# Pair 0's second stage ahead of pair 1's attention: the first segments of a fusion model on one core

## The chip, the cores and the metric

The kernel runs on one core of a Trainium2 chip. Its time is the device time of one execution in microseconds, from launch to end. Lower is better.

## What is computed

A batch of 32 items passes through a small early-fusion model of width 128. Each item has 126 tokens: 49 image patches and 77 text tokens.

```python
h = tok(x, ...)                                   # patches @ W, spinor term, layernorm, W_out
h = concatenate([h, txt], axis=1)                 # 49 + 77 = 126 tokens
h = h + attention0(layernorm(h), ...)             # causal, 8 heads, latent q and kv, rope
h = h + moe(layernorm(h), expert_sel, keys, values)   # 32 experts, top 2, relu
h = h + attention1(layernorm(h), ...)             # 8 heads
# product-key memory: 8 heads, two halves of 128 keys, top 8 of each, top 8 of the 64 sums
w_down = w_down_embed[indices]                    # 16384 x 128 table
w_up = w_up_embed[indices]
v = gelu(einsum('nd,nhkd->nhk', q_tok, w_down)) * softmax(best_s)
h = h + einsum('nhk,nhkd->nd', v, w_up)
```

Every token fetches 64 rows (8 heads by 8) of the two tables, which lie side by side in `rows`.

## The kernel before

**Stages.** The items are worked on in 16 pairs. A pair passes through three stages. Stage a is the tokenizer and the first attention (pieces `a_x` to `a_out`). Stage b is the expert layer (`b_norm1`, `b_router`, 16 steps `b_mh`, `b_m`, `b_mv`), the second attention (`b_norm2` to `b_out`) and the key search (`b_qha`, `b_keys`, `b_best`). It ends in lists of row numbers, one for each of the two items (0 and 1); `b_spread0`, `b_spread1` bring them to GpSimd's layout, and `b_idx0` writes the list of item 0 for GpSimd. Stage e fetches and uses the rows in eight quarters of up to 16 gathers: `e_dots` (products with the query), `e_values` (weights, scaling by ScalarE) and `e_up` (sums by TensorE). The last quarter's pieces and the last sum have names with z and run in the next pass.

**Programs.** Each engine runs its own list of pieces, strictly in the order of a table, and semaphores join them. `SCHEDULE` is the order of the loop: one pass does stage e of pair p, stage b of pair p+1 and stage a of pair p+2. Ahead of the loop stand three segments without a loop: `SCHEDULE` with stage a of pair 0 alone; `START` with stage b of pair 0 and stage a of pair 1; and `SCHEDULE` with e of pair 0, b of pair 1, a of pair 2, called the first pass here.

**Rows.** GpSimd issues 123 indirect gathers for each pair (62 for item 0, 61 for item 1), of 128 rows each, into a ring of four slots. For item 0 it waits for `idx_ready0` from `b_idx0`. For quarter k it waits until `e_up` of quarter k-4 has emptied the slot, and until SyncE has moved the two rows beyond token 126 out of it (`move(pair, k)`).

**SyncE.** Some row numbers don't fit the gathers: SyncE fetches 128 of them for item 0 and 176 for item 1 singly (`fetch`, 16 at a time), between the moves; ScalarE fetches 80 more for item 1 (`e_fetch0` to `e_fetch9`). All this is one queue in the order written in `serve`. In front of `serve(0)` stand `load_patches` and `load_txt` of pairs 1 and 2. `load_txt(2)` waits for `h1_sb` of pair 1, which `a_out` of pair 1 signals:

```python
sp.wait_ge(h1_sb.sem, h1_sb.at(pair, 0))      # load_txt(pair)
...
for pair in (1, 2):
    load_patches(pair)
    load_txt(pair)
serve(0, 3, first=True)
```

`e_dots3b` is the second half of the last quarter of item 0. It uses rows from the moves and single fetches, so it waits for the moves of all four slots and all single fetches of item 0. In `serve` the fourth of these moves, `move(pair, 3)`, comes behind 12 batches of 16 fetches.

Of the kernel before, what the change touches and what calls it, by code (L numbers as in the profile page):

```python
# [129 lines left out]
START = {  # L130
    "pe": """
        a_x b_hnT1 a_cs b_logits a_ck b_mh0 a_enh b_mh1 b_mv1 b_mh2 b_mv2 a_xnT b_mh3 b_mv3 a_h0 b_mh4 b_mv4
        b_mh5 b_mv5 a_hnT b_mh6 b_mv6 a_down b_mh7 b_mv7 b_mh8 b_mv8 a_cT b_mh9 b_mv9 b_mh10 b_mv10 a_q b_mh11
        b_mv11 b_mh12 b_mv12 b_mh13 b_mv13 b_mh14 b_mv14 b_mh15 b_mv15 b_mv16 a_k a_v a_scoresa b_hnT2 a_scoresb
        b_q b_k a_pTa a_pTb b_v b_scoresa b_scoresb a_pva a_pvb b_pTa b_pTb b_pva b_pvb b_oT b_out a_oT b_hnT3
        b_qha b_qhb b_keys0a a_out b_keys1a b_spread0 b_spread1
    """.split(),
    "act": """
        b_hnT1 b_logits a_ck b_m0 b_m1 b_m2 a_xnT b_m3 b_m4 b_m5 b_m6 a_hnT b_m7 b_m8 a_cT b_m9 b_m10 b_m11
        b_m12 b_m13 b_m14 b_m15 a_v b_hnT2 b_q a_expsa b_k a_expsb a_pTa a_pTb b_v b_expsa b_expsb b_pTa b_pTb  # L140
        b_oT a_oT b_hnT3 b_qha b_qhb b_softmax0
    """.split(),
    "dve": """
        b_norm1 a_x a_cs b_router a_enh b_m1 b_m2 b_m3 a_h0 b_m4 b_m5 b_m6 a_down b_m7 b_m8 b_m9 b_m10 b_m11
        b_m12 b_m13 b_m14 a_q b_m15 b_m16 a_k b_norm2 a_mx1 a_mx2 b_mx1 b_mx2 a_pvb b_pvb b_out b_keys0a
        b_keys0b b_best0a b_best0b b_idx0 b_keys1a b_keys1b a_out b_best1a b_best1b b_kept1 b_sm1_0 b_sm2_0
    """.split(),
# [1618 lines left out]
```

## Time and profile before

| | us |
|---|---|
| median of 3 runs | 2649.18 |
| lowest and highest | 2645.31, 2650.01 |
| the profiled execution | 2644.01 |
| its span | 2642.2 |

| engine | busy us | share of the span |
|---|---|---|
| TensorE | 1741.9 | 66% |
| VectorE | 1864.7 | 71% |
| ScalarE | 1125.2 | 43% |
| GpSimd | 1861.2 | 70% |

The span reaches from the first instruction to the last. The profiled execution's own time is 1.8 us more, for what lies around the span. GpSimd's busy time is that of its gathers alone; the time between two of them is not counted as busy, so its 70% doesn't say how full its queue is. VectorE and TensorE run work of three pairs at once; a wait of one of them is seen in a timeline as the idle time ahead of an instruction, with what ended it.

### The profile page before, as it was taken

To read this page: it belongs to the slowest core of one execution; us is meant where nothing else is said; L and a number is where in the kernel's file an instruction comes from. 1 tells how busy PE (TensorE), PEld (TensorE's weight loads), DVE (VectorE), ACT (ScalarE), POOL (GpSimd) and SP (SyncE) were. 2 spreads that over 40 slices of the span, in tenths; PEclk is the share of its full clock that TensorE was granted. 3 is DMA by queue.
4 is the path that set the end of the run, shared out by engine and by line. 5 is a ranking of instruction groups with operands and counts; after the bars stand their busy time and mean duration, and the time that the engine had idled before them with its cause. 6 is when DMAs were issued, how large, how long until landed. Compare 5 with 4: busy or idle time off the path is not lost.

```text
span 2642.2 us, 58737 instructions
## 1 busy us (share of the span) xinstructions
PE 1741.9 (66%) x10784; PEld 1459.1 (55%) x10784; DVE 1864.7 (71%) x10734; ACT 1125.2 (43%) x3503; POOL 1861.2 (70%) x1972
## 2 busy tenths in 40 slices
PE   5948576684857668585867858586784858666212
PEld 4736565574646557464655647465574646555212
...
GB/s 129 2 46 114 108 118 111 118 111 117 111 110 119 110 117 111 117 112 111 118 110 117 111 118 112 110 118 110 118 111 118 110 110 113 110 112 111 111 110 100
DMA packets 132244, 287.29 MB, mean 109 GB/s; under 512 B 49508, under 2 KB 66084, under 8 KB 131620
## 3 DMA queue, kind: packets, MB, share of 16 engines
...
## 4 chain that ended last, share of the span: by engine, by line
POOL 46%; issue 22%; DVE 15%; PE 9%; SPq 4%; DMA 1%; ACT 1%; DVEq 0%; POOLq 0%; ACTq 0%
POOL s_ring L466 46%; PE ps L634 7%; SPq L534 3%; DVE s_h L1332 3%; DVE s_ring L1513 2%; DVE s_i L1373 2%; PE ps L919 1%; SPq L529 1%; DVE s_s L1362 1%; DMA s_ring<-rows,s_idx 1%; PE ps L770 1%; DVE s_bpos L1395 1%; DVE s_stats L1190 1%; PE ps L639 0%; DVE s_nmx L1270 0%
## 5 line engine op out<-in xcount | busy, mean ns | idle before, releaser
L466 POOL DMA_INDIRECT s_ring<-rows,s_idx x1968 | 1861.0, 946 | 771.3 <-issue 766.2
L1103 ACT ACTIVATE s_ring<-s_ring,s_val 126x128 f32<-126x128 f32 x1955 | 586.5, 395 | 304.8 <-issue 224.8
L1513 DVE CUSTOM_DVE_ANT_0 s_ring<-s_ring,ps 126x128 f32<-126x128 f32 x1955 | 423.3, 284 | 194.3 <-DMA s_ring<-rows,s_idx 135.8
L919 PE MATMUL ps<-s_w_tok,s_ring 126*128 126x126 f32 x1955 | 337.1, 341 | 193.9 <-ACT s_ring L1103 171.2
L919 PEld LDWEIGHTS ps<-s_w_tok,s_ring 126*128 126x128 f32 x1955 | 302.2, 183 | 216.7 <-ACT s_ring L1103 179.2
L634 PE MATMUL ps<-s_w_moe,s_hidT 128*126 128x128 f32 x2048 | 300.7, 294 | 79.8 <-DVEq L1338 77.3
L634 PEld LDWEIGHTS ps<-s_w_moe,s_hidT 128*126 128x126 f32 x2048 | 275.8, 203 | 123.1 <-issue 62.0
L1332 DVE SCALAR_TENSOR_TENSOR s_h<-ps,s_wmoe,s_h 126x128 f32<-126x128 f32 x1024 | 290.3, 344 | 54.0 <-DVE s_h L1332 33.1
L634 PE MATMUL ps<-s_hnTB,s_w_moe 128*128 128x252 f32 x1024 | 305.5, 427 | 0.0
L1057 ACT ACTIVATE s_hidT<-ps 128x504 f32<-128x504 f32 x256 | 147.6, 587 | 325.5 <-PE ps L634 325.3
L634 PEld LDWEIGHTS ps<-s_hnTB,s_w_moe 128*128 128x128 f32 x1024 | 202.0, 219 | 20.8 <-issue 3.1
L634 PE MATMUL ps<-s_w_pk,s_qhT 64*126 64x128 f32 x1024 | 98.6, 356 | 160.1 <-DVE s_i L1373 159.3
L634 PEld LDWEIGHTS ps<-s_w_pk,s_qhT 64*126 64x126 f32 x1024 | 86.2, 255 | 170.7 <-DVE s_i L1373 167.9
L634 PE MATMUL ps<-s_vA,s_probT 126*126 126x17 f32 x1024 | 166.5, 314 | 20.5 <-ACT s_probT L984 20.5
L634 PEld LDWEIGHTS ps<-s_vA,s_probT 126*126 126x126 f32 x1024 | 165.5, 259 | 24.3 <-issue 22.4
L1513 DVE DVE_READ_ACCUMULATOR2_ANT s_xd<- 126x1 f32 x2032 | 170.8, 84 | 0.0
L634 PE MATMUL ps<-s_idxf,s_w_tok 126*128 126x62 f32 (+1 forms) x64 | 21.9, 445 | 195.3 <-DVE s_tail L1435 195.3
L1094 ACT ACTIVATE s_gt<-s_gu 126x16 f32<-126x16 f32 x127 | 28.1, 221 | 286.8 <-DVE s_gu L1525 281.2
L1022 ACT ACTIVATE s_prob<-ps,s_nmx 126x126 f32<-126x126 f32 x512 | 137.1, 416 | 25.3 <-DVE s_nmx L1270 24.8
L1373 DVE FIND_INDEX8 s_i<-s_s,ps 126x8 uint32<-126x128 f32 x512 | 136.7, 291 | 0.0
L634 PEld LDWEIGHTS ps<-s_idxf,s_w_tok 126*128 126x128 f32 x64 | 16.0, 311 | 206.0 <-DVE s_tail L1435 206.0
L770 PE MATMUL ps<-s_w_tok,s_prob 126*126 126x126 f32 x512 | 97.0, 337 | 24.9 <-ACT s_prob L1022 23.6
...
## 6 DMA issues: line engine op xcount, KB each, us to landing
...
s_ring<-rows,s_idx POOLq DMA_INDIRECT x1968
...
```

What stands on the lines that cost most here:

```text
L466: pool.indirect_dma_start(ring[:, k % SLOTS, r, :], None, rows, bass.IndirectOffsetOnAxis(ap=idx[:, k // HQ, col:col + 1], axis=0),).then_ ...
L534: sp.dma_start(place_of(j, at + i).bitcast(U8), row_bytes[:, bass.ds(row, ROW_BYTES)]).then_inc(fetched[j][i % 2].sem, 16)
L634: return pe.matmul(out_, lhsT, rhs, start=start, stop=stop)
L770: last = pe.transpose(ps[0:S, b, h * S:(h + 1) * S], prob[:, b * HB + h, :], ident[0:S, 0:S])
L919: last = pe.matmul(ps[0:D, 7, j * S:(j + 1) * S], row_of(k, r)[:, D:2 * D], ident[0:S, 0:S], start=k % HQ == 0 and r == 0, stop=k % HQ == ...
L1022: last = act.activation(prob[:, g, :], ps[0:S, g // HB, (g % HB) * S:(g % HB + 1) * S], ACT.Exp, bias=nmx[n][:, g:g + 1])
L1057: act.activation(hidT[:, n % 2, :, :, :].rearrange("p e j s -> p (e j s)"), bank(HID_BANKS[n % 2], 128, EG * 2 * S), ACT.Relu).then_inc(hi ...
L1094: act.activation(gt[:, k % 2, :], gu[:, k % 2, :], ACT.Tanh).then_inc(gt_sb.sem, 1)
L1103: last = act.activation(row, row, ACT.Copy, scale=val[:, k % 2, r:r + 1])
L1332: dve.scalar_tensor_tensor(h1[:, j, :], ps[0:S, m % 2, col:col + D], wmoe[:, j, e:e + 1], h1[:, j, :], ALU.mult, ALU.add).then_inc(c.sem, 1)
L1373: last = dve.max_index(i8[:, j, h, half, :], s8[:, j, h, half, :], scores)
L1513: dve.tensor_tensor_reduce(out=row, in0=row, in1=qcur[:, k // HQ, :], scale=1.0, scalar=0.0, op0=ALU.mult, op1=ALU.add, accum_out=xd[:, b, ...
```

## The change

Three things change. `START` has a new order: stage b of pair 0 runs with only the front of stage a of pair 1 in it, and pair 1's attention comes late, much of it behind `b_idx0`. The first pass gets an order of its own, `FIRST`, with ScalarE's ten fetches at new places. Three waits are added or adapted for buffers that are now used the other way round. Of the tables one line each stands here.

```diff
 START = {
     "pe": """
...
-        b_qha b_qhb b_keys0a a_out b_keys1a b_spread0 b_spread1
+        b_pTb b_pva b_pvb b_oT b_out b_hnT3 b_qha a_down b_qhb b_keys0a b_keys1a a_cT a_q b_spread0 a_k a_v
+        a_scoresa a_scoresb a_pTa a_pTb b_spread1 a_pva a_pvb a_oT a_out
...
+FIRST = {
+    "dve": """
...
+        b_m13 e_values2a a_q b_m14 e_sm2_1 a_k b_m15 b_m16 b_norm2 a_mx1 a_mx2 e_dots3a e_dots3b b_mx1 b_mx2
...
@@ a_scores_a, TensorE
+                if isinstance(pair, int) and pair == 1:
+
+                    pe.wait_ge(sub_read.sem, sub_read.at(0, 4))
@@ TensorE's program
-            run(START["pe"], pieces(True), b=0, a=1)
-            run(SCHEDULE["pe"], pieces(True), e=0, b=1, a=2)
+            run(START["pe"], pieces(False), b=0, a=1)
+            run(FIRST["pe"], pieces(True), e=0, b=1, a=2)
@@ prob_transposes, ScalarE
+                elif n == 0 and pair == 1:
+
+                    act.wait_ge(rows_sb.sem, rows_sb.at(0, 1))
@@ ScalarE's program
-            run(START["act"], pieces(True), b=0, a=1)
-            run(SCHEDULE["act"], pieces(True), e=0, b=1, a=2)
+            run(START["act"], pieces(False), b=0, a=1)
+            run(FIRST["act"], pieces(True), e=0, b=1, a=2)
@@ rope, VectorE
-                if with_b:
-
-                    dve.wait_ge(score_mm[1].sem, score_mm[1].at(pair - 2, 1))
+                if with_b or (isinstance(pair, int) and pair == 1):
+
+                    dve.wait_ge(score_mm[1].sem, score_mm[1].at(pair - 2 if with_b else 0, 1))
@@ VectorE's program
-            chains(SCHEDULE["dve"], e=0, b=1, a=2)
+            chains(FIRST["dve"], e=0, b=1, a=2)
```

`pieces(False)` leaves out the waits of pair 0's second attention for pair 1's first one, which now comes behind it. The programs of SyncE and GpSimd are unchanged.

First place: VectorE in `START`, from `b_idx0` of pair 0 (`s_idx`). `s_h<-s_h,ps` alone, of 126x256, is `a_out` of pair 1. Before:

```order
L1472 CAST s_idx<-ps 128x62
L1362 MAX s_s<-ps 126x8 x16
L1373 MAX_INDEX s_i<-s_s,ps 126x8 x16
L1287 TENSOR_TENSOR s_h<-s_h,ps 126x256
L1381 COPY ps<-s_s 126x64
L1384 TENSOR_TENSOR s_sums<-s_s,ps 126x512
L1390 MAX s_best<-s_sums 126x8 x8
L1395 MAX_INDEX s_bpos<-s_best,s_sums 126x8 x8
```

After, further on in the same segment, from the last step of item 1's list (`s_idxf`) to the first of the next segment:

```order
L1460 SCALAR_TENSOR_TENSOR s_idxf<-s_picked 126x64
L1468 TENSOR_SCALAR s_tail<-s_w_pk,s_idxf 126x61
L1471 TENSOR_SCALAR s_singles_idx<-s_idxf 126x3
L1310 RECIPROCAL s_rden<-ps 126x16
L1312 TENSOR_TENSOR s_o<-ps,s_rden 126x256
L1477 TENSOR_TENSOR s_ez<-s_best 126x64
L1486 TENSOR_REDUCE s_esum<-s_ez 126x8
L1488 RECIPROCAL s_esum<-s_esum 126x8
L1490 TENSOR_TENSOR s_wnext<-s_ez,s_esum 126x64
L1512 CAST s_idx_next<-ps 128x61
L1320 TENSOR_TENSOR s_h<-s_h,ps 126x256
L1223 BN_STATS s_stats<-s_h 126x6 x2
```

`a_out` stood behind 32 searches of the key scores (`s_s`, `s_i`); now it is the last piece of the segment, behind the weighted values of pair 1 (`s_rden`, `s_o`), and `b_norm1` of pair 1 (`BN_STATS`) follows at once.

Second place: TensorE in `START`, from the query projections of pair 0's key search (`s_hnTB,s_w_pk`) to the spread of its first list (`s_idxf`). Before:

```order
L634 MATMUL ps<-s_hnTB,s_w_pk 128x252 x8
L634 MATMUL ps<-s_w_pk,s_qhT 126x128 x16
L634 MATMUL ps<-s_w_at,s_oT 126x128 x2
L634 MATMUL ps<-s_w_pk,s_qhT 126x128 x16
L634 MATMUL ps<-s_idxf,s_w_tok 128x62
L634 MATMUL ps<-s_tail,s_w_pk 128x62
```

After:

```order
L661 MATMUL ps<-s_hnTB,s_w_pk 128x252 x4
L661 MATMUL ps<-s_w_at,s_hnTA 126x149 x2
L661 MATMUL ps<-s_hnTB,s_w_pk 128x252 x4
L661 MATMUL ps<-s_w_pk,s_qhT 126x128 x32
L732 MATMUL ps<-s_w_tok,s_cn 64x126
L733 MATMUL ps<-s_w_tok,s_cn 85x126
L732 MATMUL ps<-s_w_tok,s_cn 64x126
L733 MATMUL ps<-s_w_tok,s_cn 85x126
L661 MATMUL ps<-s_cqT,s_w_at 128x252 x2
L661 MATMUL ps<-s_idxf,s_w_tok 128x62
L661 MATMUL ps<-s_tail,s_w_pk 128x62
```

`a_down` (`s_hnTA`) now stands between the two halves of the projections, and `a_cT` (`s_cn`) and `a_q` (`s_cqT`) stand between the key scores and the spread.

Third place: VectorE in the first pass, at the end of `e_dots3b` (products with a single row and a moved row, then `s_ga`, `s_gb`, `s_gu`). Before:

```order
L1513 ISA s_single_rows,s_xd<-s_single_rows,ps 126x128
L1513 ISA s_xd 126x1
L1513 ISA s_moved_rows,s_xd<-s_moved_rows,ps 126x128
L1513 ISA s_xd 126x1
L1520 TENSOR_TENSOR s_ga<-s_xd 126x16
L1522 TENSOR_SCALAR s_gb<-s_ga 126x16
L1525 TENSOR_TENSOR s_gu<-s_gb,s_xd 126x16
L1277 RECIPROCAL s_rden<-ps 126x16
L1279 TENSOR_TENSOR s_o<-ps,s_rden 126x256
L1533 SCALAR_TENSOR_TENSOR s_gv<-s_gt,s_xd 126x16
```

After:

```order
L1546 ISA s_single_rows,s_xd<-s_single_rows,ps 126x128
L1546 ISA s_xd 126x1
L1546 ISA s_moved_rows,s_xd<-s_moved_rows,ps 126x128
L1546 ISA s_xd 126x1
L1553 TENSOR_TENSOR s_ga<-s_xd 126x16
L1555 TENSOR_SCALAR s_gb<-s_ga 126x16
L1558 TENSOR_TENSOR s_gu<-s_gb,s_xd 126x16
L1303 TENSOR_REDUCE s_nmx<-ps 126x8 x2
```

The maxima of pair 1's second attention (`s_nmx`) stood ahead of `e_dots3b` and stand behind it now; what followed it before was the division of the weighted values (`s_rden`, `s_o`) and `e_values3a`.

## Rows read from the trace of the kernel before

**Rows 1.** The page, part 4: the chain that ended last, shares by engine.

```profile
POOL 46%; issue 22%; DVE 15%; PE 9%; SPq 4%; DMA 1%; ACT 1%; DVEq 0%; POOLq 0%; ACTq 0%
```

**Rows 2.** Tile s_ring on GpSimd, whole run: count, ns min/median/max, first and last start.

```profile
L466 POOL DMA_INDIRECT s_ring<-rows,s_idx x1968: 942/946/1081, 169.5 to 2631.8; - x197
```

**Rows 3.** Windows: PE, PEld, DVE, ACT, POOL busy (instructions), PEclk, DMA share, GB/s.

```profile
50.00:55.00 5.00, 5.00 (x26) 5.00 (x24) 0.00 (x0) 1.51 (x4) 0.00 (x0) 0.50 0.00 0
...
75.00:80.00 5.00, 5.00 (x34) 3.98 (x32) 3.26 (x12) 1.61 (x3) 0.00 (x0) 1.00 0.01 3
...
500.00:1000.00 500.00, 350.30 (x2206) 293.79 (x2205) 380.64 (x2175) 224.79 (x694) 378.07 (x400) 0.78 0.40 114
```

**Rows 4.** Timeline, GpSimd: start, length, instruction, idle before it.

```profile
289.71 0.94 POOL L466 DMA_INDIRECT s_ring<-rows,s_idx  x1 [2.41 <-PE ps L919]
```

**Rows 5.** Waits of SyncE queue, 0 to 200 us: total, times, longest.

```profile
SPq L484 <- DVE s_h L1287: 164.9, 2, 111.8
```

**Rows 6.** Timeline, SyncE queue, 174 to 274 us.

```profile
176.21 0.32 SPq L484 DMA_DIRECT2D s_h<-txt  x1
...
248.59 17.78 SPq L534 DMA_DIRECT2D s_single_rows<-rows  x48
...
266.56 1.67 SPq L501 DMA_DIRECT2D s_moved_rows<-s_ring  x2
```

**Rows 7.** Timeline, VectorE, pair 1 from its second maxima to its index write.

```profile
259.85 2.32 DVE L1270 TENSOR_REDUCE s_nmx<-ps 126x8 f32<-126x1008 f32 x2 [1.65 <-PE ps L634]
...
269.99 0.29 DVE L1513 CUSTOM_DVE_ANT_0 s_ring<-s_ring,ps 126x128 f32<-126x128 f32 x1 [7.81 <-DMA s_moved_rows<-s_ring]
...
272.32 0.17 DVE L1525 TENSOR_TENSOR s_gu<-s_gb,s_xd 126x16 f32<-126x16 f32 x1
...
280.38 0.26 DVE L1277 RECIPROCAL s_rden<-ps 126x16 f32<-126x16 f32 x1 [6.97 <-PE ps L634]
...
322.19 0.22 DVE L1472 CAST s_idx<-ps 128x62 uint32<-128x62 f32 x1
```

**Rows 8.** Timeline, VectorE, pair 0 alone in its first stage.

```profile
25.57 0.67 DVE L1190 BATCH_NORM_STATS2 s_stats<-ps 126x6 f32<-126x64 f32 x4 [2.66 <-PE ps L634]
...
28.43 1.14 DVE L1210 TENSOR_SCALAR s_cn<-ps,s_mv,s_rs 126x64 f32<-126x64 f32 x4
...
44.15 2.32 DVE L1270 TENSOR_REDUCE s_nmx<-ps 126x8 f32<-126x1008 f32 x2 [5.03 <-PE ps L634]
...
60.61 0.42 DVE L1287 TENSOR_TENSOR s_h<-s_h,ps 126x256 f32<-126x256 f32 x1 [2.46 <-PE ps L634]
```

**Rows 9.** Timeline, TensorE, first segments.

```profile
50.54 6.85 PE L634 MATMUL ps<-s_vA,s_probT 126*126 126x17 f32 x32
...
86.25 0.74 PE L634 MATMUL ps<-s_w_at,s_hnTA 128*126 128x149 f32 x4
...
100.51 1.02 PE L634 MATMUL ps<-s_hnTB,s_w_moe 128*128 128x252 f32 x4
...
102.24 1.02 PE L634 MATMUL ps<-s_hnTB,s_w_moe 128*128 128x252 f32 x4
...
122.93 4.04 PE L634 MATMUL ps<-s_vA,s_probT 126*126 126x17 f32 x32
```

**Rows 10.** Timeline, VectorE, pair 0 in its second and key stages.

```profile
109.28 0.48 DVE L1190 BATCH_NORM_STATS2 s_stats<-s_h 126x6 f32<-126x128 f32 x2
...
123.06 2.32 DVE L1270 TENSOR_REDUCE s_nmx<-ps 126x8 f32<-126x1008 f32 x2 [7.14 <-PE ps L634]
...
133.88 0.26 DVE L1277 RECIPROCAL s_rden<-ps 126x16 f32<-126x16 f32 x1 [6.16 <-PE ps L634]
...
149.98 3.27 DVE L1362 MAX8 s_s<-ps 126x8 f32<-126x128 f32 x16 [7.62 <-PE ps L634]
...
167.97 0.22 DVE L1472 CAST s_idx<-ps 128x62 uint32<-128x62 f32 x1 [1.13 <-PE ps L634]
...
187.78 0.49 DVE L1190 BATCH_NORM_STATS2 s_stats<-s_h 126x6 f32<-126x128 f32 x2
```

More of the change, by code:

```diff
@@ L131 @@
     "pe": """
[L132 to L135, printed above, removed]
-        b_qha b_qhb b_keys0a a_out b_keys1a b_spread0 b_spread1
+        a_x b_hnT1 a_cs b_logits b_mh0 a_ck b_mh1 b_mv1 b_mh2 b_mv2 a_enh b_mh3 b_mv3 b_mh4 a_xnT b_mv4 b_mh5
@@ L137 @@
+        b_mv5 b_mh6 b_mv6 b_mh7 b_mv7 b_mh8 b_mv8 b_mh9 b_mv9 a_h0 b_mh10 b_mv10 b_mh11 b_mv11 b_mh12 b_mv12
+        b_mh13 b_mv13 b_mh14 b_mv14 b_mh15 b_mv15 b_mv16 a_hnT b_hnT2 b_q b_k b_v b_scoresa b_scoresb b_pTa
+        b_pTb b_pva b_pvb b_oT b_out b_hnT3 b_qha a_down b_qhb b_keys0a b_keys1a a_cT a_q b_spread0 a_k a_v
+        a_scoresa a_scoresb a_pTa a_pTb b_spread1 a_pva a_pvb a_oT a_out
     """.split(),
     "act": """
-        b_hnT1 b_logits a_ck b_m0 b_m1 b_m2 a_xnT b_m3 b_m4 b_m5 b_m6 a_hnT b_m7 b_m8 a_cT b_m9 b_m10 b_m11
@@ L140 @@
-        b_m12 b_m13 b_m14 b_m15 a_v b_hnT2 b_q a_expsa b_k a_expsb a_pTa a_pTb b_v b_expsa b_expsb b_pTa b_pTb
-        b_oT a_oT b_hnT3 b_qha b_qhb b_softmax0
+        b_hnT1 b_logits a_ck b_m0 b_m1 b_m2 b_m3 b_m4 a_xnT b_m5 b_m6 b_m7 b_m8 b_m9 b_m10 b_m11 b_m12 b_m13
+        b_m14 b_m15 b_hnT2 b_q a_hnT b_k b_v b_expsa b_expsb b_pTa b_pTb b_oT b_hnT3 b_qha b_qhb a_cT a_v
+        a_expsa a_expsb a_pTa a_pTb a_oT b_softmax0
     """.split(),
     "dve": """
-        b_norm1 a_x a_cs b_router a_enh b_m1 b_m2 b_m3 a_h0 b_m4 b_m5 b_m6 a_down b_m7 b_m8 b_m9 b_m10 b_m11
@@ L145 @@
-        b_m12 b_m13 b_m14 a_q b_m15 b_m16 a_k b_norm2 a_mx1 a_mx2 b_mx1 b_mx2 a_pvb b_pvb b_out b_keys0a
-        b_keys0b b_best0a b_best0b b_idx0 b_keys1a b_keys1b a_out b_best1a b_best1b b_kept1 b_sm1_0 b_sm2_0
+        b_norm1 a_x a_cs b_router b_m1 b_m2 a_enh b_m3 b_m4 b_m5 b_m6 b_m7 b_m8 b_m9 a_h0 b_m10 b_m11 b_m12
+        b_m13 b_m14 b_m15 b_m16 b_norm2 b_mx1 b_mx2 b_pvb b_out a_down b_keys0a b_keys0b b_best0a b_best0b a_q
+        b_idx0 b_keys1a b_keys1b a_k b_best1a a_mx1 a_mx2 b_best1b a_pvb b_sm1_0 b_sm2_0 b_kept1 a_out
@@ new lines @@
+    """.split(),
+}
+FIRST = {
+    "pe": """
+        a_x b_hnT1 a_cs b_logits b_mh0 b_mh1 b_mv1 b_mh2 b_mv2 a_ck b_mh3 a_enh b_mv3 b_mh4 b_mv4 b_mh5 b_mv5
+        b_mh6 a_xnT b_mv6 a_h0 b_mh7 b_mv7 b_mh8 b_mv8 b_mh9 b_mv9 e_up0a b_mh10 b_mv10 b_mh11 b_mv11 b_mh12
+        a_hnT b_mv12 a_down b_mh13 e_up0b b_mv13 b_mh14 a_cT b_mv14 b_mh15 a_q b_mv15 a_k b_mv16 a_v e_up1a
+        a_scoresa a_scoresb b_hnT2 e_up1b b_q a_pTa a_pTb a_pva b_k e_up2a b_v b_scoresa b_scoresb a_pvb e_up2b
+        b_pTa b_pTb b_pva b_pvb b_oT b_out e_up3a e_up3b a_oT b_hnT3 e_back0 b_qha b_qhb b_keys0a b_keys1a
+        e_up4a e_up4b b_spread0 a_out e_up5a e_up5b e_up6a e_up6b b_spread1
+    """.split(),
+    "act": """
+        b_hnT1 b_logits e_softmax1 b_m0 b_m1 a_ck b_m2 b_m3 b_m4 b_m5 a_xnT e_dots0b b_m6 b_m7 b_m8 e_values0a
+        e_values0b b_m9 b_m10 e_dots1b e_fetch0 b_m11 a_hnT e_dots2b b_m12 b_m13 e_fetch1 a_cT b_m14 b_m15
+        e_values1a e_values1b e_fetch2 a_v e_values2a e_values2b e_fetch3 b_hnT2 a_expsa a_expsb a_pTa a_pTb b_q
+        b_k e_fetch4 b_v e_fetch5 b_expsa b_expsb b_pTa e_dots3b b_pTb e_values3a e_dots4b b_oT e_values3b
+        e_back0 b_hnT3 b_qha b_qhb e_dots5b e_values4a e_fetch6 e_values4b e_values5a e_dots6b a_oT e_values5b
+        e_values6a e_fetch7 b_softmax0 e_values6b e_fetch8 e_fetch9
+    """.split(),
+    "dve": """
+        b_norm1 a_x e_idx1 e_sm1_1 e_take b_router b_m1 a_cs e_dots0a e_dots0b b_m2 b_m3 a_enh b_m4 e_dots1a
+        b_m5 e_dots1b b_m6 e_values0a b_m7 b_m8 a_h0 b_m9 b_m10 e_dots2a e_dots2b b_m11 a_down b_m12 e_values1a
+        b_m13 e_values2a a_q b_m14 e_sm2_1 a_k b_m15 b_m16 b_norm2 a_mx1 a_mx2 e_dots3a e_dots3b b_mx1 b_mx2
+        e_dots4a e_dots4b e_values3a a_pvb b_pvb e_values4a b_out e_dots5a e_dots5b e_sum0 e_values5a b_keys0a
+        b_keys0b b_best0a b_best0b e_dots6a b_idx0 e_dots6b b_sm1_0 b_keys1a e_values6a b_keys1b b_best1a
+        b_best1b a_out b_sm2_0 b_kept1
```

## The prediction

> **What bounds the kernel now.** The page first: in the chain that ended last GpSimd's gathers are the largest member by far, and "issue", the next, is mostly the gaps between them [rows 1]. There are 1968 of them. They go out from 169.5 to 2631.8 us, about 1.25 us apart (400 in 500 us) [rows 2, 3], which is 2460 of the 2462 us between them. The reader is to see a queue that never rests once it has begun. So the time has three parts: the start of the first gather, 1968 steps of 1.25 us, and every pause in them; the 10.4 us behind the last gather stay. There is one real pause, 2.41 us ahead of the 95th gather (its number 94), which waited for TensorE to empty a ring slot [rows 4]. From 289.71 us 29 more steps lead to pair 1's first gather at 289.71 + 29 x 1.25 = 326.0 us. Behind it there is no pause that a change in the first segments could fill, so the question is where pair 1's first gather will stand; the end moves with it one for one.
>
> Two chains lead there. One is the first gather plus 123 steps (153.8 us). The other begins in `a_out` of pair 1. SyncE's program has `load_txt(2)` ahead of `serve(0)`, and it waits for that `a_out`: 111.8 us in one wait [rows 5]. It gets on at 176.21. Only then does SyncE list and fetch pair 0's single rows. It is then busy without a rest, about 0.37 us for each fetch (48 in 17.78), to the copies of `move(0, 3)` at 266.56 [rows 6], and VectorE's `e_dots3b` has waited 7.81 us for just these [rows 7]. From there pair 1's second attention and key stage run to the index write `b_idx0` at 322.19 [rows 7], 3.8 us ahead of its gather. The clock matters for short steps: the granted clock is 0.50 in some stretches (1.2 GHz) and 1.00 in others (2.4 GHz) [rows 3].
>
> **The change, term by term.** SyncE's and GpSimd's programs stay as they are.
>
> Term 1, the first gather. In START pair 1's `a_down`, `a_q` and `a_k` leave pair 0's expert steps. `a_down` takes 25.57 to 29.57, 4.0 us [rows 8], the others 0.68 each; but the steps then go by TensorE, 1.73 us for each (100.51 to 102.24) [rows 9], so of 5.4 us I take 4.3 (between 3 and 5.4), and `b_norm2` moves from 109.28 to 105.0 [rows 10]. From it to `b_mx1` at 123.06 there are 13.8 us, 7.14 of them waiting while TensorE works on pair 1's scores, transposes and weighted values (4.04 us) [rows 9, 10]. Without that work I count 3.1 us of norm and 6.3 of transposes, q, k, v and scores at full clock: 9.4, which gives back 4.4. The 10.8 us to `b_pvb` (133.88) stay, or are 10.4 to 13.3 by the clock: the same 32 matmuls took 4.04 and 6.85 us [rows 9]. Between `b_out` and `b_keys0a` `a_down` comes in. Its matmuls (0.74 us [rows 9], twice that at the low clock) stand between the two halves of the query projections, and its 4.0 us on VectorE start behind them. The gap was 7.62 us [rows 10]; it becomes 8.3 to 10.7, and I add 2.3. `a_q` hides in the 1.13 us that VectorE waits ahead of `b_idx0` [rows 10]. Sum: 4.3 + 4.4 - 2.3 = 6.4 us earlier, so `b_idx0` at 161.6 and the first gather at 163.1 (bounds 159.5 and 166).
>
> Term 2, `a_out` of pair 1. Before, it ended 8 us behind `b_idx0`. Now most of the attention lies behind `b_idx0`: the keys and places of image 1 (7.8 us: from 167.97 to 176.2, less `a_out`'s own 0.4) and `a_k` make 8.5; then v, mask and scores 5.0, as for pair 0 alone (the idle of 5.03) [rows 8]; maxima to the end of `a_out` 16.9 (44.15 to 61.03 for pair 0 alone, its 32 matmuls at the low clock) [rows 8]; and `b_spread1`, which stands ahead of the weighted values on TensorE, waits for `b_best1b`, 1.3. Sum 31.7: `a_out` ends at 161.6 + 31.7 = 193.3. All at the full clock it is 187, with slower scores 196. Before it was 176.2, so SyncE begins 17.1 us later. Queued behind that wait are all of pair 0's single fetches and moves.
>
> Term 3, SyncE to `e_dots3b`: 269.99 - 176.21 = 93.8 us [rows 6, 7]. It holds no wait that could shrink except 3 us for the list to land, so it stays: 287.1. VectorE gets there early: before, it took 72 us from `b_norm1` (187.78) to `b_mx1` (259.85) [rows 7, 10], and now it begins right behind `a_out`.
>
> Term 4, `e_dots3b` to `b_idx0` of pair 1, 52.2 us before [rows 7]. FIRST has `e_dots3b` ahead of `b_mx1`, where the old order has it behind `b_mx2`. So the maxima, exponentials and weighted values of pair 1, which before used SyncE's delay, now stand behind it: 2.4 us of `e_dots3b` and 10.4 to 13.3 from the maxima to `b_pvb`, against 10.4 (269.99 to 280.38) before. That costs 2.4 to 5.3; I take 4.7, near the low clock, since VectorE waited 6.97 us for these 32 matmuls here too [rows 7]. In return `b_keys1a` (3.3 [rows 10]), `e_sum0` (0.3) and `e_dots6b` (2.4, as `e_dots3b` from 269.99 to 272.49 [rows 7]) leave the stretch ahead of `b_idx0`: 6.0 us back. The fewer products between `b_out` and `b_keys0a` give 0.3 more, since there the key stage waits for the projections anyway. Sum 52.2 + 4.7 - 6.3 = 50.6 (46.8 to 53.2). `b_idx0` stands at 287.1 + 50.6 = 337.7, the gather 1.5 behind at 339.2, against 326.0: 13.2 us later.
>
> What hides at no cost: the 123 gathers of pair 0 end their issue at 163.1 + 153.8 = 316.9, so 22 us of slack swallow any pause inside them (`e_up0b` or `e_up3b` may come some us too late for its slot). ScalarE's fetches lie in waits of that engine; with the slack gone they would cost what SyncE loses in waiting for their end before `enlist(1, 1)`.
>
> 13.2 us on the profiled execution's 2644.0 is 2657.2. That execution lies 5.2 below the median of the three runs, 2649.2 (2645.3 to 2650.0). On the median it is 2662.4; I predict 2662.
>
> One rule of the Trainium skill speaks against term 3: "DMA: Bandwidth & Descriptors", section "Issuing engines are not separate DMA queues", holds the sequencer's time to start a DMA to be usually small beside the DMA. By that SyncE would catch up within a few us and its late start would be harmless. The trace disagrees here: about 0.37 us of SyncE for each 1 KB fetch, and no rest in 90 us.
>
> **Rivals.** (A) Faster. SyncE's late start is harmless, because its list shrinks or `e_dots3b` can wait without holding the rest. Then only the gather chain counts: pair 1's first gather at 316.9 instead of 326.0, 9.1 us faster, about 2640. For it speaks that the turned order does bring the first gather forward; against it the 7.81 us wait, which exists already with SyncE 17 us earlier. It decides if `e_dots3b` could start before about 265. Chance 0.10.
> (B) Nothing measurable. All short steps of terms 1, 2 and 4 at the full clock, `a_out` at 187 and term 4 at 46.8: 187 + 93.8 + 46.8 + 1.5 = 329.1, 3.1 us later, about 2652. For it: 75 to 80 us had clock 1.00; against: 50 to 55 had 0.50 with TensorE wholly busy [rows 3], and TensorE idles much in these stretches. Chance 0.14 for all that ends within 5.3 us of before.
> (C) Slower still. The delay passes on to pair 2: `e_fetch7` to `e_fetch9` stand last in FIRST, SyncE waits for them before it lists image 1 of pair 1, and the next `e_dots3b` is later against its gathers. I count about 2 us of slack left there; if it is missed, up to 6 us more: about 2668. Chance 0.14.
> The forecast itself (5.3 to 18.5 us slower): 0.62.
>
> **How the numbers follow.** About 0.2% (5.3 us) is what a measurement of this kernel can tell from no change. Slower: the forecast and (C), 0.76. Same: (B), 0.14. Faster: (A), 0.10. The range leaves out (A) and the far ends: from 2649, near the low bound of the forecast with 2 to 3 us for the scatter of the runs, to 2672, high bound plus part of (C).
>
> **What would show it.** In the new profile: the first gather at 159 to 166 us; SyncE's `load_txt` wait ending at 187 to 196 instead of 176.2; `e_dots3b` waiting on DMA `s_moved_rows` for 10 us or more, near 287, followed directly by the maxima; GpSimd with one gap or two that sum to some 20 us before its 124th gather near 339, and even steps from there. I am wrong if the maxima of pair 1 are not held by that wait, if SyncE needs clearly less than 90 us from its first list to `move(0, 3)`, or if further pauses appear after pair 1.

## The result, and the profile after

| | median us | lowest to highest | executions |
|---|---|---|---|
| before | 2646.08 | 2642.86 to 2650.01 | 5 |
| changed | 2660.07 | 2657.36 to 2665.36 | 5 |

The changed kernel is slower: 1.0052 of the time before, 95% interval 1.0041 to 1.0063, about 14 us. 2662 was predicted, with 2649 to 2672 as the range. The profiled execution of the changed kernel is the longest of the five (2665.36 us, span 2663.6), so its extra is 21.4 us and not 14. A second profile of the same kernel, read below, has 14.2.

The chain that ended last, in the changed kernel, shares by engine ([rows 1] before):

```profile
POOL 37%; issue 21%; DVE 21%; PE 11%; SPq 6%; DMA 1%; ACT 1%; DVEq 1%; POOLq 0%; ACTq 0%
```

GpSimd lost 9 points of the chain, VectorE gained 6, TensorE 2 and SyncE's queue (SPq) 2: more of the path leads through the other engines. The gathers of the changed kernel, on GpSimd (count, ns min/median/max, first and last start; [rows 2] before):

```profile
L493 POOL DMA_INDIRECT s_ring<-rows,s_idx x1968: 941/947/1082, 167.2 to 2653.0; - x197
```

They begin 2.3 us earlier than before and end 21.2 later. The timeline of GpSimd, changed kernel, 300 to 440 us (start, length, instruction, idle before it), all idle times over 1 us ([rows 4] before):

```profile
316.89 0.94 POOL L493 DMA_INDIRECT s_ring<-rows,s_idx  x1 [11.99 <-PE ps L949]
...
341.53 0.94 POOL L493 DMA_INDIRECT s_ring<-rows,s_idx  x1 [8.67 <-issue]
...
421.49 0.95 POOL L493 DMA_INDIRECT s_ring<-rows,s_idx  x1 [2.58 <-PE ps L949]
```

The first idle time is a ring slot that `e_up3` of pair 0 had not emptied. The second is the wait for `b_idx0` of pair 1: its first gather stands at 341.53, where it stood at 326.0. The third is a slot of pair 1 (`e_up0`). Why `b_idx0` is late shows on two engines. SyncE's queue, changed kernel, 195 to 300 us ([rows 6] before):

```profile
197.91 0.32 SPq L511 DMA_DIRECT2D s_h<-txt  x1
...
202.74 12.21 SPq L561 DMA_DIRECT2D s_single_rows<-rows  x32
...
270.12 17.77 SPq L561 DMA_DIRECT2D s_single_rows<-rows  x48
...
288.08 1.67 SPq L528 DMA_DIRECT2D s_moved_rows<-s_ring  x2
```

and its waits to 360 us ([rows 5] before):

```profile
SPq L511 <- DVE s_h L1320: 133.1, 1, 133.1
```

SyncE waits for `a_out` of pair 1 until 197.9 instead of 176.2, and everything behind it is shifted by as much. VectorE, changed kernel, pair 1 from `e_dots3b` to its index write ([rows 7] before):

```profile
291.98 0.29 DVE L1546 CUSTOM_DVE_ANT_0 s_ring<-s_ring,ps 126x128 f32<-126x128 f32 x1 [26.88 <-DMA s_moved_rows<-s_ring]
294.28 2.31 DVE L1303 TENSOR_REDUCE s_nmx<-ps 126x8 f32<-126x1008 f32 x2
...
307.56 0.26 DVE L1310 RECIPROCAL s_rden<-ps 126x16 f32<-126x16 f32 x1 [5.73 <-PE ps L661]
...
340.16 0.22 DVE L1505 CAST s_idx<-ps 128x62 uint32<-128x62 f32 x1
```

The wait for the moved rows grew from 7.81 to 26.88 us, and the maxima (`s_nmx`) follow it at once.

### The profile page after: what moved, and what is told of

Read it like the earlier page. It is cut to its first block, busy times and chain, and to the rows that moved or that the text cites. A ratio compares the mean times of both kernels' runs of the same rounds, so it can differ in the third digit from the quotient of the medians.

```text
span 2663.6 us, 58739 instructions
## 1 busy us (share of the span) xinstructions
PE 1755.2 (66%) x10784; PEld 1469.2 (55%) x10784; DVE 1857.1 (70%) x10734; ACT 1126.2 (42%) x3503; POOL 1864.5 (70%) x1972
## 4 chain that ended last, share of the span: by engine, by line
POOL 37%; issue 21%; DVE 21%; PE 11%; SPq 6%; DMA 1%; ACT 1%; DVEq 1%; POOLq 0%; ACTq 0%
POOL s_ring L493 37%; PE ps L661 9%; SPq L561 4%; DVE s_h L1365 3%; DVE s_ring L1546 3%; DVE s_i L1406 3%; DVE s_s L1395 2%; SPq L556 1%; PE ps L949 1%; DVE s_bpos L1428 1%; DVE s_stats L1223 1%; PE ps L666 1%; DMA s_ring<-rows,s_idx 1%; DVE s_best L1423 1%; PE ps L800 1%
## 5 line engine op out<-in xcount | busy, mean ns | idle before, releaser
L661 PEld LDWEIGHTS ps<-s_vA,s_probT 126*126 126x126 f32 x1024 | 167.3, 261 | 17.6 <-issue 15.8
L1546 DVE DVE_READ_ACCUMULATOR2_ANT s_xd<- 126x1 f32 x2032 | 164.6, 81 | 0.0
```

Of the source, the lines that this page charges most:

```text
L661: return pe.matmul(out_, lhsT, rhs, start=start, stop=stop)
L1546: dve.tensor_tensor_reduce(out=row, in0=row, in1=qcur[:, k // HQ, :], scale=1.0, scalar=0.0, op0=ALU.mult, op1=ALU.add, accum_out=xd[:, b, ...
```

## The experiments

All were timed in turn with the kernel before on the same chip. "First", "pair 1" and "pair 2" are the starts of the first gather of pairs 0, 1 and 2 in the one profiled execution of each kernel.

| kernel | ratio to before | 95% | first | pair 1 | pair 2 |
|---|---|---|---|---|---|
| before | 1 | | 169.5 | 326.0 | 479.7 |
| changed | 1.0052 | 1.0041 to 1.0063 | 167.2 | 341.5 | 497.9 |
| e9: changed, again | 1.0045 | 1.0031 to 1.0059 | 165.0 | 337.1 | 493.5 |
| e1: changed, SyncE's loads later | 0.9991 | 0.9982 to 1.0000 | 164.6 | 323.1 | 479.7 |
| e2: before, same edit | 1.0023 | 1.0014 to 1.0032 | 170.5 | 335.3 | 489.2 |
| e3: before with FIRST | 0.9996 | 0.9987 to 1.0005 | 170.3 | 324.3 | 478.1 |
| e4: changed without FIRST | 1.0061 | 1.0047 to 1.0075 | 163.8 | 344.7 | 498.6 |
| e5: changed, maxima first | 1.0040 | 1.0026 to 1.0053 | 164.0 | 331.1 | 492.3 |
| e6: before, text behind the lists | 0.9989 | 0.9980 to 0.9998 | 171.5 | 326.0 | 479.8 |
| e7: e1 with q, k ahead | 1.0002 | 0.9993 to 1.0011 | 163.6 | 324.9 | 481.1 |
| e8: e1 with `a_down` late | 1.0013 | 1.0004 to 1.0022 | 165.8 | 332.4 | 488.8 |
| e10: changed, `move(0, 3)` ahead | 1.0035 | 1.0023 to 1.0047 | 167.3 | 326.1 | 495.1 |
| e11: e3 and e6 together | 0.9983 | 0.9974 to 0.9992 | 174.1 | 328.1 | 481.9 |
| e12: e1 with maxima first | 0.9988 | 0.9979 to 0.9997 | 164.0 | 322.4 | 478.9 |

**e1: is it SyncE's late start?** In the changed kernel `load_txt(2)` and `load_patches(3)` go behind batches 4 and 5 of pair 0's fetches.

```diff
-            for pair in (1, 2):
-                load_patches(pair)
-                load_txt(pair)
-            serve(0, 3, first=True)
+            load_patches(1)
+            load_txt(1)
+            load_patches(2)
+            serve(0, 3, 2, first=True)
...
                 fetches(pair, 0, (4, 5))
+                if first:
+                    load_txt(txt_of)
+                    load_patches(ahead)
                 move(pair, 1)
```

> The changed kernel, with SyncE's load_txt(2) and load_patches(3) moved from ahead of the first lists to behind the batches 4 and 5 of pair 0's single fetches. Theory 1 (SyncE's queue): the lists start at about 167 us instead of 198, e_dots3b waits no more and starts at about 265, where VectorE reaches it; pair 1's index write follows 48 us later at about 314, so pair 1's first gather goes out at 321 to 323, straight behind pair 0's last, instead of 341.5. Time about 2639 to 2643 us, ratio to before 0.997 to 0.999, some 20 us below the changed kernel. Theory 2 (VectorE itself is late, since b_norm1 of pair 1 starts only at 198, and SyncE's lateness is a bystander): no more than 5 us below the changed kernel, ratio 1.003 to 1.005.

Measured: 0.9991, just above the 0.997 to 0.999 that I had expected; the loss is gone, and with it the wait ahead of `e_dots3b`. SyncE's queue in this kernel, 160 to 262 us:

```profile
162.05 0.93 SPq L542 DMA_DIRECT2D s_singles<-s_singles_idx  x1
...
214.15 0.32 SPq L511 DMA_DIRECT2D s_h<-txt  x1
...
257.05 1.66 SPq L528 DMA_DIRECT2D s_moved_rows<-s_ring  x2
```

VectorE in the same kernel, `e_dots3b` and the maxima of pair 1:

```profile
264.38 0.28 DVE L1549 CUSTOM_DVE_ANT_0 s_ring<-s_ring,ps 126x128 f32<-126x128 f32 x1
...
272.05 2.32 DVE L1306 TENSOR_REDUCE s_nmx<-ps 126x8 f32<-126x1008 f32 x2 [5.14 <-issue]
```

The list is fetched at 162.05 instead of 198.35, `e_dots3b` starts at 264.38 without a wait, and pair 1's first gather comes at 323.1. What holds the maxima now is a wait of 5.14 us, which the profile calls issue here; in e8, with the same pieces in the same order, it is 5.25 us and put down to TensorE's scores. Pair 2's first gather is at 479.7, where the kernel before has it, 18.2 us ahead of the changed kernel's. So the late start of SyncE's queue is the cause of the loss against the kernel before.

The edit does more than undo the delay: SyncE starts 14.6 us earlier than in the kernel before, too. The fair partner is therefore e6 below, the old order with nearly the same edit: 0.9989 against 0.9991. With SyncE out of the way the turned order neither loses nor gains. Its first gather is some 6 us earlier, but `b_idx0` of pair 1 isn't: from the first gather to pair 2's it takes 315.1 us here and 308.3 in e6.

**e2: the same edit in the kernel before.**

> The kernel before, with the same move in SyncE's program and nothing else. Theory 1: SyncE starts its lists at about 168 instead of 176, the wait of 7.8 us ahead of e_dots3b goes, and with it the pause of 2.4 us ahead of the 95th gather; nothing else can come out of it, as GpSimd is full from there. 2 to 3 us faster, ratio 0.999. Theory 2: no change, the pause stays.

Measured: 1.0023, a miss, and one of the experiment. The old order has `a_h0` of pair 2 at 209 us, and it needs the text, which SyncE now loads at 216.67. VectorE in this kernel:

```profile
218.82 0.48 DVE L1193 BATCH_NORM_STATS2 s_stats<-s_h 126x6 f32<-126x128 f32 x2 [9.05 <-DMA s_h<-txt]
```

All behind it is late by this, `e_up0` of pair 0 too, and GpSimd stands 11.08 us ahead of its 63rd gather. The edit took one wait away and made another. With the new START and FIRST the norm of `a_h0` stands at 226.7 us or later (231.9 in e1, with the text loaded at 214.15), so e1 isn't hit.

**e3 and e4: the two halves of the change alone.** e3 is the kernel before with FIRST in the first pass; e4 is the changed kernel with SCHEDULE there.

```diff
-            run(SCHEDULE["pe"], pieces(True), e=0, b=1, a=2)
+            run(FIRST["pe"], pieces(True), e=0, b=1, a=2)
```

> The kernel before with the new order FIRST for the first pass alone; START as before. Theory 1: SyncE starts at 176.2 as before, so e_dots3b starts at 270 and pair 1's index write 48 us behind it, at 318, ahead of need; e_up2 comes earlier, so the pause ahead of the 95th gather goes and pair 1's first gather stands at 323.5. 2 to 3 us faster, ratio 0.999: the loss is START's alone. Theory 2 (the order FIRST, with the maxima behind e_dots3b, is what loses): 5 to 15 us slower, ratio 1.002 to 1.005.

> The changed kernel with the old order SCHEDULE in the first pass; the new START alone. Theory 1: SyncE starts at 198, e_dots3b at 292, pair 1's index write 52 us later at 344, its gather at 345.7, perhaps later where e_up2 holds the gathers too: 18 to 23 us slower than before, ratio 1.007 to 1.009. Theory 2: the loss goes with FIRST, ratio 0.998 to 1.000.

Measured: 0.9996 and 1.0061. FIRST alone is no change that these runs can tell, START alone is the whole loss (a little less than the 1.007 to 1.009 that I had expected). In e3 `a_out` is at 176.6 and `e_dots3b` at 271.4, and the pause ahead of the 95th gather is gone, as expected: pair 1's first gather comes 154.0 us behind the first one, 156.5 before. In e4 `a_out` is at 194.2, and on VectorE `e_dots3b` comes 94.8 us behind it:

```profile
289.02 0.29 DVE L1546 CUSTOM_DVE_ANT_0 s_ring<-s_ring,ps 126x128 f32<-126x128 f32 x1 [19.93 <-DMA s_moved_rows<-s_ring]
```

e4 also has two pauses inside pair 0's gathers, 14.24 us from one gather to the next ahead of the 63rd and 15.13 ahead of the 95th, for `e_up0` and `e_up2`. It is these two that set pair 1's first gather here: it follows pair 0's last one without a pause, at 344.7, while `b_idx0` was done 3.6 us before (341.1). The first is there because the first gather is 5.7 us earlier and `e_up0` 6.9 us later than before, as is `b_norm1` of pair 1, which starts right behind the late `a_out`. `e_up2` stands behind the weighted values, which wait for `e_dots3b`. So both come of the same late `a_out`, one through VectorE and one through SyncE. FIRST puts these sums earlier: in the changed kernel neither pause is there, only the one ahead of the 111th gather.

**e5: the order of the maxima and `e_dots3b`.**

```diff
-b_norm2 a_mx1 a_mx2 e_dots3a e_dots3b b_mx1 b_mx2
+b_norm2 a_mx1 a_mx2 e_dots3a b_mx1 b_mx2 e_dots3b
```

> The changed kernel with one edit: in FIRST VectorE takes the maxima of pair 1's second attention (b_mx1, b_mx2) ahead of e_dots3b, as the old order did. SyncE is as in the changed kernel, so e_dots3b should still wait to about 292 us. My theory (term 4): the exponentials and weighted values then lie inside SyncE's delay again; b_pvb follows e_dots3b after about 10 us instead of 15.6, and pair 1's first gather comes about 5 us earlier (336 to 337 instead of 341.5). Ratio to before 1.003 (1.002 to 1.004), against 1.0052 for the change. Rival (the delay of e_dots3b itself carries everything, by what stands behind it on ScalarE and TensorE, whatever VectorE's order): no change, 1.005.

Measured: 1.0040. VectorE in this kernel:

```profile
273.70 2.32 DVE L1303 TENSOR_REDUCE s_nmx<-ps 126x8 f32<-126x1008 f32 x2 [10.68 <-PE ps L661]
...
288.75 0.29 DVE L1546 CUSTOM_DVE_ANT_0 s_ring<-s_ring,ps 126x128 f32<-126x128 f32 x1 [12.73 <-DMA s_moved_rows<-s_ring]
...
295.95 0.25 DVE L1310 RECIPROCAL s_rden<-ps 126x16 f32<-126x16 f32 x1
```

Pair 1's first gather, at 331.1, is earlier than the 336 to 337 that I had expected. The weighted values (`s_rden`) come 7.2 us behind `e_dots3b` instead of 15.6, and wait for nothing. `e_dots3b` to `b_idx0` takes 41.0 us against 48.2: the term exists, and the order is worth 7 us while SyncE is late. But inside pair 1's gathers there are then steps of 5.73 us (for `e_up0`) and 4.09 (for `e_up2`), against one of 3.86 in e9, so of 6.0 us at pair 1 (331.1 against 337.1) 1.2 are left at pair 2.

**e6: the repaired edit in the kernel before.** `load_txt(2)` goes behind the two lists, so that it comes before `a_h0` needs it.

```diff
-            for pair in (1, 2):
-                load_patches(pair)
-                load_txt(pair)
-            serve(0, 3, first=True)
+            load_patches(1)
+            load_txt(1)
+            load_patches(2)
+            serve(0, 3, 2, first=True)
```

> The kernel before with SyncE's load_txt(2) moved behind the two lists and two batches of pair 0's single fetches (its place in the later passes), load_patches(2) still ahead. It is early enough for pair 2's a_h0 (needed near 208 us; a_out of pair 1 is done at 176). Theory: SyncE begins about 8 us earlier, e_dots3b's wait of 7.8 us goes, and pair 1's first gather falls back to the end of pair 0's gathers, 323 to 324 instead of 326.0: ratio 0.999 (0.998 to 1.000). It separates the two effects of the failed attempt before it, in which the same move put the text too late. Rival: SyncE's late start matters only in the turned order; ratio 1.000 and the first gather of pair 1 stays at 326.

Measured: 0.9989. `e_dots3b` waits 0.99 us instead of 7.81 and stands at 265.22, `b_idx0` of pair 1 at 318.0. Pair 1's first gather comes 154.5 us behind the first one, 156.5 before. It still stands at 326.0, as the rival had it, but only because this execution's first gather lies 2 us later than before's, inside the scatter of the five kernels with the old START (169.5 to 174.1). The ratio is the theory's, and its interval ends just short of 1.

**e7: ScalarE's and TensorE's order in front of the maxima, on top of e1.**

```diff
-b_hnT2 a_expsa a_expsb a_pTa a_pTb b_q b_k e_fetch4 b_v e_fetch5
+b_hnT2 a_expsa b_q b_k a_expsb a_pTa a_pTb b_v e_fetch4 e_fetch5
@@ FIRST, TensorE
-b_q a_pTa a_pTb a_pva b_k e_up2a b_v b_scoresa b_scoresb
+b_q b_k a_pTa a_pTb a_pva b_scoresa b_scoresb b_v e_up2a
```

> The changed kernel with SyncE's two loads moved behind pair 0's fetches (as in the first experiment), and in FIRST also pair 1's b_q and b_k copied by ScalarE ahead of a_expsb, a_pTa and a_pTb, TensorE's q, k and scores ahead of a_pva, and e_fetch4, e_fetch5 behind b_v. Theory: with SyncE out of the way the maxima (272.05 in that experiment, 5.14 us of waiting) are held by ScalarE's copies, so they come 3 to 5 us earlier and b_idx0 of pair 1 with them, near 318 instead of 321.8. Pair 1's first gather then goes by the end of pair 0's gathers, 320 to 321 instead of 323.1: ratio 0.998 (0.9975 to 0.999) against 0.9991. Rival: ScalarE's order only shifts the wait to the exponentials and weighted values: 0.999.

Measured: 1.0002, a miss. Pair 1's keys are copied at 263.16 instead of 269.54, but the maxima gain 1.6 us only (270.41), and `b_v` and the exponentials slip behind them: weighted values at 290.77 against 288.96. ScalarE's copies weren't what held the maxima. TensorE in this kernel shows what did (transposes of pair 2's probabilities, its first 16 weighted values, pair 1's scores):

```profile
265.85 0.65 PE L803 MATMUL ps<-s_w_tok,s_prob 126*126 126x126 f32 x4 [0.37 <-ACT s_prob L1055]
266.43 1.90 PE L664 MATMUL ps<-s_vA,s_probT 126*126 126x17 f32 x16
268.26 2.08 PE L664 MATMUL ps<-s_kT,s_qT 32*126 32x126 f32 x32
```

Contrary to what I wrote ahead of the run, the edit left pair 1's scores behind `a_pTa`, `a_pTb` and `a_pva`. The keys were there from 263.75, and the scores began 4.5 us later, when these pieces, paced by ScalarE's exponentials for pair 2, were done. In e1 the same pieces stand ahead of the scores (270.82). An order with the scores ahead of `a_pTa` wasn't run.

**e8: `a_down` of pair 1 behind `b_idx0`, on top of e1.**

```diff
@@ START, VectorE
-b_pvb b_out a_down b_keys0a b_keys0b b_best0a b_best0b a_q b_idx0 b_keys1a
+b_pvb b_out b_keys0a b_keys0b b_best0a b_best0b b_idx0 a_down a_q b_keys1a
@@ START, TensorE
-b_qha a_down b_qhb b_keys0a b_keys1a a_cT a_q b_spread0 a_k
+b_qha b_qhb b_keys0a b_keys1a b_spread0 a_down a_cT a_q a_k
```

> As the first experiment (the changed kernel with SyncE's two loads moved), and in START pair 1's a_down behind b_idx0 of pair 0, on TensorE behind b_spread0. Term 1 counted 2.3 us for a_down ahead of b_keys0a: the first gather of all should come 2.3 us earlier, at 162.3 (161.5 to 163) instead of 164.6. Pair 1's attention ends some 4 us later, and with SyncE no longer behind it that should cost nothing before the maxima; pair 1's first gather is then still set by b_idx0 of pair 1, near 323: ratio 0.999 (0.998 to 1.001). Rival: the later a_out delays b_norm1 of pair 1 and all behind it one for one, 4 us: 1.001.

Measured: 1.0013. From the start of `b_out` to `b_keys0a` it takes 11.3 us (135.42 to 146.68), against 13.5 in the changed kernel and 12.7 to 13.5 in the others with `a_down` there: it costs 1.4 to 2.2 us, nearly the 2.3 of the sum. The first gather isn't earlier all the same, since in this execution the maxima to the weighted values took 13.3 us (term 1, below). And the rival holds: `a_out` comes at 206.0, 11 us later than in e1 and not 4, `b_norm1` of pair 1 follows it at once, and `b_idx0` of pair 1 falls from 321.8 to 331.1. With SyncE out of the way the next chain behind `a_out` is VectorE's own.

**e9: the changed kernel once more.**

> The changed kernel once more, with nothing altered. Its profile was taken in the slowest of its five executions; four other profiles with the same START had the first gather at 163.6 to 165 us, not at 167.2, and in all of them VectorE waited 10.02 us for the second attention's scores with TensorE's granted clock at 0.50. If that wait belongs to the new START and only the rest of the 167.2 to that execution, this profile has 10.02 again, the first gather at 163.5 to 165.5, a_out of pair 1 at 195 to 196 and pair 1's first gather at 338 to 340. Rival: the changed kernel as a whole is slower ahead of its first gather than the others; 167 again. Ratio to before 1.005 (1.0035 to 1.0065).

Measured: 1.0045. VectorE in this execution, `b_norm2` to `b_idx0` of pair 0 and `e_dots3b`:

```profile
104.60 0.48 DVE L1223 BATCH_NORM_STATS2 s_stats<-s_h 126x6 f32<-126x128 f32 x2 [0.15 <-DVE s_h L1365]
...
117.74 2.32 DVE L1303 TENSOR_REDUCE s_nmx<-ps 126x8 f32<-126x1008 f32 x2 [10.02 <-PE ps L661]
...
127.84 0.26 DVE L1310 RECIPROCAL s_rden<-ps 126x16 f32<-126x16 f32 x1 [7.79 <-PE ps L661]
...
163.48 0.22 DVE L1505 CAST s_idx<-ps 128x62 uint32<-128x62 f32 x1 [0.55 <-PE ps L661]
...
287.24 0.29 DVE L1546 CUSTOM_DVE_ANT_0 s_ring<-s_ring,ps 126x128 f32<-126x128 f32 x1 [26.36 <-DMA s_moved_rows<-s_ring]
```

The first gather is at 165.0, `a_out` at 192.86 (some 2 us earlier than I had expected), pair 1's first gather at 337.1 and pair 2's 13.8 later than before. The wait of 10.02 us is there again.

**e10: `move(0, 3)` ahead of 48 fetches.**

```diff
-                fetches(pair, 1, (1, 2, 3))
+                if not first:
+                    fetches(pair, 1, (1, 2, 3))
                 move(pair, 3)
+                if first:
+                    fetches(pair, 1, (1, 2, 3))
```

> The changed kernel with one edit in SyncE's first serve: move(0, 3) stands ahead of the three batches of image 1's fetches (48, 17.8 us) that stood in front of it. load_txt(2) is where it was, so SyncE begins at 195 to 198 as in the changed kernel, and nothing is left out. Theory (term 3: SyncE is busy without rest, so the end of its queue's work sets e_dots3b): e_dots3b 17 to 18 us earlier, at 271 to 274; pair 1's first gather at 322 to 325 instead of 339 to 341, and with a pause of some 3.5 us behind it for pair 1's first e_up a ratio of 1.000 (0.999 to 1.002). Rival (it is the late start as such: the lists, moves or gathers that e_dots3b needs come late whatever the fetches between): e_dots3b stays beyond 285, ratio 1.004 to 1.005.

Measured: `e_dots3b` at 273.29, 18.7 us earlier, as the theory has it, and pair 1's first gather at 326.1, 1.1 us beyond the 322 to 325 that I had expected. The ratio is 1.0035 and not 1.000: a half miss. SyncE's queue in this kernel, 255 to 365 us:

```profile
268.10 2.99 SPq L528 DMA_DIRECT2D s_moved_rows<-s_ring  x4
272.69 37.05 SPq L561 DMA_DIRECT2D s_single_rows<-rows  x96
...
358.07 1.72 SPq L528 DMA_DIRECT2D s_moved_rows<-s_ring  x2
```

VectorE in this kernel, the last quarter of pair 0:

```profile
362.18 0.29 DVE L1549 CUSTOM_DVE_ANT_0 s_ring<-s_ring,ps 126x128 f32<-126x128 f32 x1 [9.26 <-DMA s_moved_rows<-s_ring]
```

GpSimd in this kernel, the idle times over 1 us inside pair 1's gathers:

```profile
415.02 0.94 POOL L493 DMA_INDIRECT s_ring<-rows,s_idx  x1 [11.56 <-PE ps L952]
...
458.81 0.94 POOL L493 DMA_INDIRECT s_ring<-rows,s_idx  x1 [4.08 <-PE ps L952]
```

The work of the queue didn't shrink; only one item of it was served sooner. The move of pair 0's last slot still comes at 358.07, VectorE stands 9.26 us for it, `e_up0` of pair 1 is late, and the gather behind it goes out at 415.02. In e9 it went out at 417.2, though pair 1's first gather was 11 us later there. So 15.4 us won at pair 1 against the changed kernel came back as steps of 12.5 and 5.0 us, where that had one of 3.5.

**e11: FIRST and e6 together on the kernel before.**

> The kernel before with FIRST in the first pass (as the third experiment) and load_txt(2) behind the two lists (as the sixth). Each alone let pair 1's gathers follow pair 0's with a pause under 1 us. If, as I hold, pair 1's first gather then goes by the gather chain alone, both together bring no more than either: pair 1's first gather 153.9 behind the first, no pause behind it, ratio 0.999 (0.998 to 1.000). Rival: the slack that the two make together shortens something later: 0.998 or less.

Measured: 0.9983, the best of all and faster than both kernels, at a median of 2645.27 us against 2649.65 of before. From the first gather to pair 2's it takes 307.8 us, which is two pairs of 123 steps with no pause: there is nothing left to win between these two. The ratio lies between the theory's 0.999 and the rival's 0.998 and can't be told from e6 by these intervals.

**e12: e1 with the maxima ahead of `e_dots3b`.**

> The first experiment (SyncE's two loads moved behind pair 0's fetches) with VectorE's maxima of pair 1 ahead of e_dots3b. With SyncE out of the way e_dots3b doesn't wait, so the order of the two should matter little: the maxima come at 267 to 272, held by TensorE's scores, and pair 1's b_idx0 at 319 to 324. Ratio 0.999 (0.998 to 1.000), as the first experiment. Rival (term 4 is a cost of its own, 5 us whether SyncE is late or not): pair 1's first gather 3 us earlier and the ratio 0.998.

Measured: 0.9988, as e1. Pair 1's first gather is 158.4 us behind the first one, 158.5 in e1. The maxima wait 7.68 us for TensorE's scores here, ahead of `e_dots3b`: the term of e5 is there only while `e_dots3b` has to wait longer than the scores.

## Why the prediction was right, step by step

The forecast held: the mechanism is the one named, and the loss is 14 us against 13.2. That the sum came so close is in part luck. In e9 the first gather is 1.9 us later than forecast, the way to the end of `a_out` 1.9 shorter, `e_dots3b` to `b_idx0` 2.1 shorter, and a pause of 2.6 us behind pair 1's first gather was not in the sum at all. Of the changed kernel there are two profiles; the second (e9) is the more usual one.

| step | predicted | profile | e9 |
|---|---|---|---|
| first gather | 163.1 | 167.2 | 165.0 |
| end of `a_out` of pair 1 | 193.3 | 197.9 | 193.3 |
| from SyncE's start to `e_dots3b` | 93.8 | 94.1 | 93.9 |
| `e_dots3b` to `b_idx0` | 50.6 | 48.2 | 48.5 |
| pair 1's first gather, later by | 13.2 | 15.5 | 11.1 |
| pair 2's first gather, later by | 13.2 | 18.2 | 13.8 |

**Term 1, the first gather.** 167.2 lies beyond my bound of 166; e9 lies inside. Over the eight profiles with the changed START's front (all but e8) the mean is 164.9, over the five with the old one 171.2: 6.2 us earlier, where I had 6.4. The parts were mis-sized and made up for each other by luck. By the same means, `b_norm2` comes 5.0 us earlier, not 4.3 (6.0 and 4.7 in the two profiles). From `b_norm2` to the maxima I counted 9.4 us at full clock, and it is 13.1 in all of them, which gives back 0.8 (0.7 against the profile before) instead of 4.4. From the maxima to the weighted values the mean falls by 1.5 us, where I had nothing: single executions show 10.8 or 14.2 with the old START and 10.1 or 13.3 with the new one. Why the 4.4 us weren't there shows in the windows of the kernel before (PE, PEld, DVE, ACT, POOL busy, granted clock, DMA share, GB/s):

```profile
105.00:110.00 5.00, 4.11 (x29) 3.57 (x29) 4.31 (x15) 0.59 (x1) 0.00 (x0) 1.00 0.00 0
110.00:115.00 5.00, 3.75 (x44) 2.30 (x41) 3.48 (x14) 1.15 (x3) 0.00 (x0) 1.00 0.00 0
115.00:120.00 5.00, 3.14 (x18) 2.09 (x19) 0.92 (x1) 5.00 (x19) 0.00 (x0) 1.00 0.01 3
```

and of the changed kernel:

```profile
105.00:110.00 5.00, 2.70 (x6) 1.46 (x6) 1.25 (x6) 0.64 (x2) 0.00 (x0) 0.50 0.00 0
110.00:115.00 5.00, 3.93 (x20) 2.83 (x24) 0.00 (x0) 1.58 (x4) 0.00 (x0) 0.50 0.00 0
115.00:120.00 5.00, 2.50 (x33) 1.90 (x26) 2.32 (x2) 2.35 (x10) 0.00 (x0) 0.50 0.00 0
120.00:125.00 5.00, 5.00 (x23) 4.37 (x24) 0.00 (x0) 3.79 (x12) 0.00 (x0) 0.50 0.01 3
```

Pair 1's attention kept TensorE at work between the expert steps and the second attention, at a granted clock of 1.00 (2.4 GHz). Without it TensorE stands during the norm, and the transposes, q, k, v and scores run at 0.50 (1.2 GHz). From 105 to 120 us the other four kernels with the old START have 1.00 throughout, too, and all nine with the new one have 0.50 from 110 to 115. All nine show the same wait of 10.02 us ahead of the maxima. From the maxima to the weighted values it took 13.3 us in this profile, with the granted clock at 0.50 from 120 to 130 us, and 10.1 in e9, where it was 0.57 and 0.77 in the two halves of that stretch; I had 10.8 with bounds 10.4 and 13.3. `a_down` cost 2.3 in this profile, as predicted (13.5 against 11.2 from `b_out` to `b_keys0a`), and 1.9 in e9; e8 takes it back.

**Term 2.** From `b_idx0` to the end of `a_out`: 32.2 and 29.8 us, predicted 31.7.

**Term 3.** 94.1 and 93.9 us against 93.8, though SyncE started 17 to 22 us later: nothing in this stretch shrank. From its first list (198.35) to the end of `move(0, 3)` (289.75) SyncE issues for 78 of 91 us. The rest is the 2.8 us for the list to land and pauses of 1.3 to 1.6 us ahead of most batches, which are as long in the kernel before, so "without a rest" was nearly right. To the end of `move(0, 6)`, the last of `serve(0)` (339.8), it is 141 us of the 154 that a pair has. e1 and e10 show it from both sides. That is the place where the Trainium skill ("DMA: Bandwidth & Descriptors", "Issuing engines are not separate DMA queues") would have led the other way, to SyncE catching up and rival A. But the section sets the issue of one DMA against that DMA, and no run here shows how long a single fetch takes to land, so "the trace disagrees" said too much; what the traces show is that 0.37 us for each fetch, summed, fills the queue. The row of 48 fetches in 17.77 us is the same after as before.

**Term 4.** The order against `e_dots3b` cost 5.2 us (15.6 against 10.4), predicted 4.7; the rest of the stretch is 9.2 shorter, predicted 6.3. From `b_keys0a` to `b_idx0` it is 5.9 us (24.0 to 18.1), where I had 6.0; from the weighted values to `b_keys0a` it is 3.3 (17.9 to 14.5), where I had 0.3. Both signs were right, and e5 confirms the first.

**The rivals.** (A) fell with the wait of 26.88 us. (B) fell with the clock. Of (C) only a pause behind pair 1 came, for `e_up0` of pair 1, 2.3 us longer than a step in the profile and 2.6 in e9. It is the further pause behind pair 1 that I had named as a sign of being wrong. It isn't where (C) had put it: `e_dots3b` of pair 1 waits 2.2 us only, and e1, where SyncE isn't late, has the same step (3.8 us). It comes in all eight kernels in which pair 1's first gather goes out right behind `b_idx0`, and in none of the six in which `b_idx0` is done some us before; why wasn't taken apart. The first pauses inside pair 0 (12.9 us in the profile, 10.7 in e9) cost nothing, as I had said: pair 0's last gather then starts by 332, before `b_idx0` (340.2). The last 3 us of the 21.4 are no step of the change: in that execution the gathers from pair 2 on took 2155.1 us instead of 2152.1, and in e9 2152.4.

What stays open is how much an order with pair 1's scores ahead of pair 2's transposes would bring once SyncE is out of the way.
